# Graph network with a soft mixture of experts: one form of indirect gather for every row, with the bounds check

## The diff under test

The two helpers that issue a gather, one for own slots and one for left slots, become one. The left form had `bounds_check=bound, oob_is_err=False`, where `bound` is a register that holds the last row of the table (ROWS - 1), and the own form had neither. Now all 17 gathers of a tile have both. The order of the gathers, their indices, their sizes, their destinations and their semaphores stay as they are; no index of an own slot lies beyond the table.

```diff
-                    def gather_own(c):
-                        slot = SLOT["own", c]
-                        pool.indirect_dma_start(
-                            rows[:, slot, :], None, table[l][0:ROWS, :],
-                            bass.IndirectOffsetOnAxis(ap=gidx[:, k % 2, slot:slot + 1], axis=0)
-                            ).then_inc(rows_in[slot], 16)
-
-                    def gather_left(c):
-                        slot = SLOT["left", c]
+                    def gather(slot):
                         pool.indirect_dma_start(
                             rows[:, slot, :], None, table[l][0:ROWS, :],
                             bass.IndirectOffsetOnAxis(ap=gidx[:, k % 2, slot:slot + 1], axis=0),
                             bounds_check=bound, oob_is_err=False).then_inc(rows_in[slot], 16)
...
                         for c in run:
-                            gather_own(c)
+                            gather(SLOT["own", c])
                         if r < LEFT:
...
-                            gather_left(r)
+                            gather(SLOT["left", r])
```

## The program it belongs to

```python
def gcn_conv(x, edge_index, W, b, n_nodes):          # N = 6250 nodes, D = 768, 106250 edges, sorted by dst
    ...
    dinv = where(deg > 0, rsqrt(deg), 0)
    norm = dinv[src] * dinv[dst]
    h = x @ W.T
    msg = h[src] * norm[:, None]
    out = segment_sum(msg, dst, num_segments=n_nodes)
    return out + b

def reference(x, src, dst, ...):
    x = x + gcn_conv(relu(gcn_conv(layernorm(x), W1, b1)), W2, b2)
    x = x + soft_moe(layernorm(x))                   # 8 experts with 4 slots each
    return x
```

## The kernel as it stood

| | before |
|---|---|
| median of the runs | 2564.98 us |
| the profiled execution, its own time | 2563.54 us |
| its span in the trace | 2561.8 us |
| PE busy | 2020.0 us (79%) |
| DVE busy | 1728.3 us (67%) |
| POOL busy | 1687.2 us (66%) |
| ACT busy | 537.9 us (21%) |
| DMA queue q0 (software dynamic) | 135968 packets, 633.20 MB, 69.0% of 16 engines |
| granted TensorE clock, mean | 0.952 |

### Profiler output for the unedited kernel

The page is one execution under the profiler, slowest core; times in us unless marked ns, Lnnn a source line. Parts: engine busy times, 40 slices in busy tenths (PEclk is TensorE's granted clock), DMA queues, the critical chain, the costliest instruction groups (busy, mean ns, idle before and its releaser), DMA issues.

```text
span 2561.8 us, 27441 instructions
## 1 busy us (share of the span) xinstructions
PE 2020.0 (79%) x7718; PEld 1222.6 (48%) x7719; DVE 1728.3 (67%) x2260; ACT 537.9 (21%) x985; POOL 1687.2 (66%) x1755
## 2 busy tenths in 40 slices
PE   6813888888888888888867888888888888888688
PEld 6811444444444444454524455454545555455334
DVE  7755677777777777777646677676767677766326
ACT  6961111111111111111101122222222222222300
POOL 3074777777777777777657777777777777775000
PEclk9999999999999999998969999999999999999789
DMA  9499999999999999999879999999999999998938
GB/s 323 146 387 338 325 331 331 330 330 339 329 337 335 332 335 336 336 329 329 308 258 331 385 354 351 348 356 353 354 353 361 351 351 357 347 346 308 300 119 318
DMA packets 230113, 838.17 MB, mean 327 GB/s; under 512 B 61820, under 2 KB 62604, under 8 KB 230044
## 3 DMA queue, kind: packets, MB, share of 16 engines
q0 software_dynamic: 135968, 633.20, 69.0%
q1 hardware_dynamic: 66260, 162.17, 17.3%
q10 hardware_dynamic: 27836, 42.21, 4.5%
HBM read 787.56 MB, written 82.00 MB: 339 GB/s over the span
## 4 chain that ended last, share of the span: by engine, by line
DMA 32%; POOL 21%; issue 16%; PE 14%; DVE 10%; ACT 4%; SPq 1%; DVEq 0%; POOLq 0%; ACTq 0%
DMA rows<-table_layer,gidx 27%; POOL rows L668 13%; POOL rows L675 7%; DVE acc L1141 6%; PE work L1387 5%; PE left L1413 3%; DMA table_layer<-xstage 2%; ACT logits L740 1%; ACT xsT L729 1%; PE left L1463 1%; SPq L573 1%; DVE agg L1143 1%; DMA rows<-xnew 1%; DVE agg L1188 1%; PE acc L1512 1%
## 5 line engine op out<-in xcount | busy, mean ns | idle before, releaser
L1141 DVE TENSOR_TENSOR acc<-acc,rows 128x768 f32<-128x768 f32 x1078 | 1039.8, 965 | 601.2 <-DMA rows<-table_layer,gidx 560.0
L668 POOL DMA_INDIRECT rows<-table_layer,gidx x1176 | 1112.6, 946 | 358.4 <-issue 296.9
L1387 PE MATMUL work<-WT,aggT 128*128 128x384 f32 x2352 | 840.7, 517 | 139.2 <-DVE row_idx L1049 126.1
L1413 PE MATMUL left<-rows,hot 128*128 128x384 f32 x1960 | 751.2, 514 | 234.4 <-DMA rows<-table_layer,gidx 226.2
L1387 PEld LDWEIGHTS work<-WT,aggT 128*128 128x128 f32 x2352 | 467.7, 202 | 508.6 <-DVE row_idx L1049 154.7
L1413 PEld LDWEIGHTS left<-rows,hot 128*128 128x128 f32 x1960 | 346.9, 194 | 517.1 <-DMA rows<-table_layer,gidx 349.9
L675 POOL DMA_INDIRECT rows<-table_layer,gidx x490 | 493.6, 1007 | 149.3 <-issue 133.7
L829 ACT ACTIVATE aggT<-fixed 128x768 f32<-128x768 f32 x98 | 79.4, 810 | 700.2 <-PE fixed L1363 700.2
L799 ACT ACTIVATE acc<-rows 128x768 f32<-128x768 f32 x98 | 79.8, 814 | 439.7 <-DVE agg L1188 415.4
L816 ACT ACTIVATE xsT<-fixed 128x768 f32<-128x768 f32 x49 | 39.7, 810 | 363.3 <-PE fixed L1374 363.3
L1143 DVE SCALAR_TENSOR_TENSOR agg<-self_row,self_weight,acc 128x768 f32<-128x768 f32 x98 | 99.4, 1014 | 6.8
(11 more groups left out here) (316 smaller groups left out, 1276.9 us busy)
## 6 DMA issues: line engine op xcount, KB each, us to landing
self_row<-table_layer SPq DMA_DIRECT2D x98, 384.0 KB, 7.0
rows<-table_layer,gidx POOLq DMA_INDIRECT x1666, 5.9
xstage<-in_x SPq DMA_DIRECT2D x67, 384.0 KB, 8.0
xs<-in_x SPq DMA_DIRECT2D x58, 384.0 KB, 6.5
xnew<-xs SPq DMA_DIRECT2D x49, 384.0 KB, 5.3
table_layer<-ynext SPq DMA_DIRECT2D x48, 384.0 KB, 5.3
table_layer<-xstage ACTq DMA_DIRECT2D x40, 384.0 KB, 11.6
xstage<-xnew SPq DMA_DIRECT2D x21, 384.0 KB, 5.9
```

The costliest lines, as they stand in the source:

```text
L668: pool.indirect_dma_start(rows[:, slot, :], None, table[l][0:ROWS, :], bass.IndirectOffsetOnAxis(ap=gidx[:, k % 2, slot:slot + 1], axis=0) ...
L1141: dve.tensor_tensor(acc[:, :, 0:H], acc[:, :, 0:H], halves(row), ALU.add).then_inc(S["added"], 1)
L1387: m = pe.matmul(work[:, h, 0:H], aggT[:, kc, :], WT[l][:, kc, h * H:(h + 1) * H], start=kc == 0, stop=kc == KC - 1)
L1413: m = pe.matmul(left[:, h, 0:H], hot[:, b, c, :], rows[:, slot, h * H:(h + 1) * H], start=c == 0, stop=c == LEFT - 1)
```

## On the chip

Slower: a run takes 2.2% more time than it did.

| | before | after |
|---|---|---|
| median of 8 runs | 2565.17 us (2564.18 to 2569.27) | 2621.06 us (2619.55 to 2624.32) |
| the profiled execution, its own time | 2563.54 us | 2621.67 us |
| its span | 2561.8 us | 2619.9 us |
| POOL busy | 1687.2 us | 1744.9 us |
| DVE busy | 1728.3 us | 1728.0 us |

The ratio is 1.0217 (95% interval 1.0206 to 1.0228): the kernel is slower by 56 us. 2636 us were predicted, with 2624 to 2642 as the range. The direction holds; the size is 15 us less, and lies 3 us outside the range.

What follows compares the result with a forecast made beforehand. The prediction took POOL to bound both layers, with no slack: 1176 own gathers x 61 ns = 71.7 us, and 2565.0 + 71.7 = 2636.7 us. It forecast 2636 us, range 2624 to 2642 us.

Steps and rivals of the forecast that it cites:

- POOL sets the pace in both layers: Both layers: gathers plus fixed 0.30 us gaps fill POOL's time, so all 1176 own gathers' added cost counts.
- The price is that of the check and not of the dropped indices: Own gathers: the check costs 61 ns; under the rival they stay at 946 ns, time 2565 us (within 0.2%: chance 0.06).
- A slower POOL gives the rest more room, and no second cost follows: Both layers: DMA queues, VectorE and TensorE only get more room, so nothing is added to the 71.7 us.
- The forms differ by 61 ns: Own gathers take 946 ns, left ones 1007; giving 1176 own gathers the left form costs 1176 x 61 ns = 71.7 us.
- None of the 71.7 us is given back: Whole kernel: the full cost of the 1176 own gathers stays in the time, 2565.0 + 71.7 us.
- The row taken as support: Third group of checked gathers, short rows with no index to drop: 1043 ns, taken to show the check costs by itself.

Runs made afterwards that it cites:

- a fifth: Kernel before, with own gather 0 also checked in layer 1 and all own gathers but 2 and 3 checked in layer 2: 2593.89 us, ratio 1.0109.

## Looking back

### Why the prediction was wrong in size and right in direction

**POOL sets the pace in both layers, so what a gather costs it is paid in full: right, and this is the main cause.** The bounds check makes a gather 50 to 52 ns longer on POOL (946 to 948 ns without it, 998 with it), 1176 gathers got it, and none could hide it. The gathers grew from 1606.2 to 1664.4 us in total, 58.2 us, and the span by 58.1 us; the idle time ahead of them stayed at 508 us, with no wait for a slot over 0.3 us before or after. With the check on the own gathers of layer 2 alone, half of them, the kernel took 2592.2 us, 26.6 more. With the check taken from all gathers, the left ones too, it took 2548.0 us, 17.7 less, although it moved 27.9 MB more.

**The price is that of the check and not of the dropped indices: right.** An own gather drops no index, and rose from 948 to 998 ns. A left one without the check fell from 1007 to 946 ns, the same as an own one.

**A slower POOL gives the rest more room, and no second cost follows: right.** The DMA share fell from 0.97 to 0.95 in layer 2 and the median from issue to landing of a gather from 5.9 to 5.5 us at the same bytes; VectorE was busy for 1728.0 us against 1728.3. TensorE was busy for 14.7 us more (2034.7 against 2020.0) at a granted clock of 0.948 against 0.952, but it made no gather wait over 0.3 us for its slot.

**"The forms differ by 61 ns", so the change costs 1176 x 61 ns: this step failed.** It took 1007 less 946 ns from the checked left gathers and the unchecked own ones, which are mixed in the kernel before, and gave the own gathers the duration that the left ones had in that mix. But 9 to 10 ns of the 1007 were not the check's. They were the price of a single checked gather among unchecked ones, and were gone once all were checked: all 17 places of a tile then took 996 to 999 ns in layer 2. That the order sets them was seen directly, too: with only two gathers of a tile unchecked in layer 2, the two checked ones right behind them cost 1009 and 1006 ns and the other checked ones 997 to 998. The term 1176 x 61 ns = 71.7 us should have been 1176 x 52 ns = 61.2 us.

**"None of the 71.7 us is given back": this failed with it.** The 490 left gathers, which the change does not touch, fell from 1007 to 998 ns, which gives back 4.4 us. 61.2 - 4.4 = 56.8 us is close to what the medians show (55.9 us); the profiled pair shows 58.1, of which 1.6 us are single gathers of over 1.05 us in layer 1 (0.8 us above 1 us each in total before, 2.4 us after).

**The row taken as support was misread.** As support for the 61 ns the prediction named a third group of checked gathers, 49 of short rows issued ahead of the layers, with 1043 ns. This was a mean. The view of that line in the kernel before has the median beside it (min/median/max ns):

```profile
L642 POOL DMA_INDIRECT rows<-src_windows,ynext x49: 992/997/1222, 125.7 to 190.4; - x49
```

Forty-nine checked gathers, one behind the other, cost 997 ns at the median, and some long ones up to 1222 pull the mean up. That is the price of a checked gather with only checked ones around it, 51 ns over an unchecked one, and it stood in the trace before the change. With it the sum would have been 1176 x 51 ns - 490 x 10 ns = 55 us, or 2620 us against the measured 2621.

The start of layer 1 in the kernel before shows the same. Here POOL comes from these checked gathers and one more (L327), and enters the mix of own (L668) and left (L675) ones:

```profile
214.26 1.00 POOL L327 DMA_INDIRECT ynext<-table_layer,over_idx  x1 [22.83 <-DMA table_layer<-xstage]
215.56 0.96 POOL L668 DMA_INDIRECT rows<-table_layer,gidx  x1 [0.30 <-issue]
216.82 0.99 POOL L675 DMA_INDIRECT rows<-table_layer,gidx  x1 [0.30 <-issue]
218.12 0.96 POOL L668 DMA_INDIRECT rows<-table_layer,gidx  x1 [0.30 <-issue]
219.38 0.96 POOL L668 DMA_INDIRECT rows<-table_layer,gidx  x1 [0.30 <-issue]
220.65 0.94 POOL L668 DMA_INDIRECT rows<-table_layer,gidx  x1 [0.30 <-issue]
221.90 1.00 POOL L675 DMA_INDIRECT rows<-table_layer,gidx  x1 [0.30 <-issue]
```

The first three own gathers take 0.96 us and the first left one 0.99; after two own ones in a row the own ones fall to 0.94 to 0.95 and the left ones rise, to the 1.01 us of the rest of the layer. So first the unchecked ones are dearer, and then the checked ones.

### What to carry to other kernels

When an engine works without a gap over the fixed one between its instructions, every nanosecond added to one of them counts in full, even if the page of the profile shows it only 66% busy: multiply the count by the mean plus the fixed gap and see whether the stretch is full. Nanoseconds taken away are another matter: with the check gone from all gathers POOL had 29 us less to do and the kernel took 17.7 us less, since POOL then waited 10 us for slots, behind one load that came late while the DMA queues were full. A price taken as the difference of two groups is that of the groups in their present order; where the change makes all of them alike, look for a stretch in which they already are alike, and read its median and not its mean. A bounds check on an indirect gather is worth leaving out where no index can be out of range and POOL sets the pace.

### What the runs showed of the hardware

- A gather of 128 rows of 3 KB keeps POOL busy for 946 ns and then leaves a gap of 0.305 us before the next, with the bounds check it is 997 to 998 ns and the same gap. The Trainium skill, "DMA: Bandwidth & Descriptors", section "SWDGE vs HWDGE vs iDMA", says that for a DMA issued from GpSimd software on that engine works out the descriptors. The traces agree in so far as the same 128 rows keep POOL busy for 51 ns more with the check, while their size makes no difference: 997 ns at the median for checked gathers of 128 rows of 192 bytes, and 998 ns for 3 KB.
- The same gather costs 10 to 12 ns more when its form, checked or unchecked, is not the expected one (958 to 960 ns against 948, 1006 to 1010 against 998), and two unexpected ones in a row turn the expectation over. The rule was formed after four runs and then forecast the duration at all 34 places of a fifth, two of them by their medians, in which checking one more gather made two untouched unchecked gathers behind it dearer, from 948 to 958 and 959 ns. What in the engine does it stays open.
- The indices that the check drops cost POOL nothing that can be seen: the last left gather of a tile, which has most of them, took 1008 ns in layer 2 and the first 1008 (means of 49).
